# Twenty layer-norm Newton steps move from GpSimd to VectorE, in five operations for seven

## The chip, the cores and the metric

One core of a Trainium2 chip. The metric is device time in microseconds of one execution of the program. The engines are PE (matrix products), ACT (functions), DVE (vectors), POOL (GpSimd) and SP (which only issues DMAs); each works through its own instructions in the order written, and semaphores are the only tie between them.

## The reference, cut to what matters

A small transformer tower over four images, tokens of width 256, 257 of them each. A patch embedding ends in a norm without a bias; then two layers, each with an attention and a feed-forward part, and a layer norm ahead of each of the four parts:

```python
h = _L0_tok_ref(x, W, gamma)          # (h - mu) * rsqrt(var + EPS) * gamma, then the class token
h = h + _L0_attn_ref(_layernorm(h), ...)      # softmax attention, 16 heads
h = h + _L0_ffn_ref(_layernorm(h), ...)       # r * (relu(k)^2 @ W_v), token-shifted
h = h + _L1_attn_ref(_layernorm(h), ...)      # linear attention by an exponential feature map
h = h + _L1_ffn_ref(_layernorm(h), ...)       # shared expert + 2 of 8 routed experts
```

That makes (1 + 4) x 4 = 20 norms. Each needs 1/sqrt(var + EPS) of every token.

## The kernel before

The 258 padded tokens of an image lie as three tiles of 86 partitions (`X[:, b, t, :]`), so one norm's mean and variance are 86x3 numbers each (`mv`). Four stages follow one another, overlapping: the embedding and first projections (to about 66 us), the attention of layer 0 (to about 240), the feed-forward part of layer 0 with layer 1's attention and expert routing (to about 409), and the experts.

The order of work is written by hand: `timetable()` gives every step a time, `walk()` sorts by it, and every engine's program goes through the same walk and emits its part of each step. So the place of a step in the walk sets its place in an engine's queue, whatever is ready. Steps that matter here, with b for the batch and s for which of the four norms:

- `("tokd", b)` and `("st", s, b)`: DVE computes the statistics (`statistics()`, L1132 and L1135); ACT then computes an estimate of 1/sqrt by Ln and Exp (L857, L859), and POOL refines it by one Newton step (L1063 to L1074). POOL's part stands in the walk at the statistics, so it follows them as soon as POOL comes to it. It leaves `rstd` and `mrs` = -mean x rstd.
- `("tokn", b)`: DVE scales the embedding by `rstd` (`X`, L1184 and L1186). `("ln", s, b)`: ACT writes the normalised tile `xn` with `rstd` and `mrs` (L871), three instructions. Both wait on the semaphore `rstd_ok`, counted by norms. DVE has nothing to do at `ln`.
- `xt`/`xf`: PE transposes `xn` (L564), ACT and DVE copy it out as a high and a low half (`XTh`, `XTl`, or `XMh`, `XMl` ahead of the experts).
- `p1`, `p2`, `pv`: scores, their maxima on DVE (`mx`, L1209), exponentials on ACT (`P`), products. `qsplit` and `split` halve q, k and the weights into a rounded part by a cast on ACT and the rest by a subtraction on POOL (`ql`, L1097; `Wql`, `We` and others, L1079). SP stores q and k and loads the next weights only after these subtractions; loads of the head stacks (`stk`) stand in the same queue of SP.
- Layer 1: `v1` (DVE adds a bias, `v1t`, L1292), `ke` and `qe` (exponentials on ACT, `q1e`), `zn` (DVE: `zl`, `zz`, L1309, L1310), `gate` and `cwT` (the routing: ten small DVE operations, among them `glog` L1332, `gs` L1339, `gr` L1340 and comparisons of 86x192, L1346 to L1349, that end in `cw`, which PE transposes, L773).

`link(ins)` on DVE makes the next instruction wait for the one given, by a semaphore of its own.

Of the kernel before, what the change touches and what calls it, by code (L numbers as in the profile page):

```python
# [38 lines left out]
EPS = 1e-5  # L39
F32 = mybir.dt.float32  # L40
F32R = mybir.dt.float32r
ALU = mybir.AluOpType
# [120 lines left out]
def walk():  # L163

    for _, step in sorted(timetable(), key=lambda entry: entry[0]):
        yield step
    for b in range(B):
        for e in range(NE + 1):
            yield ("expert", b, e)
            if b == 0 and e + 4 <= NE:  # L170
                yield ("split", 10 + e)
# [18 lines left out]
    s for s in walk() if s[0] in FREED_BY or s[0] in V_STEPS - {"pv", "tok"})}  # L190

ST_NO = {s: n for n, s in enumerate(s for s in walk() if s[0] in ("tokd", "st"))}
XT_NO = {s: n for n, s in enumerate(s for s in walk() if s[0] == "xt")}
LN_NO = {s: n for n, s in enumerate(s for s in walk() if s[0] == "ln")}

# [13 lines left out]
def tower(nc, xp, w_tok, rows, cls_rows, consts, weights, experts, out):  # L209
# [14 lines left out]
    st = sb(ctx, "st", [TC, NC, 6])  # L224
    mv = sb(ctx, "mv", [TC, len(ST_NO), NC, 2])
    lnv = sb(ctx, "lnv", [TC, len(ST_NO), NC])
    rst0 = sb(ctx, "rst0", [TC, len(ST_NO), NC])
    nwt = sb(ctx, "nwt", [TC, len(ST_NO), NC])
    rstd = sb(ctx, "rstd", [TC, len(ST_NO), NC])
    mrs = sb(ctx, "mrs", [TC, len(ST_NO), NC])  # L230
# [123 lines left out]
    n = (size1 - 2 * n_f + sizeA - 4 * EXPERT) // EXPERT  # L354
# [39 lines left out]
    def sem(name):  # L394
        return ctx.enter_context(nc.semaphore(name))
# [7 lines left out]
    a_full, a_free = sem("a_full"), sem("a_free")  # L403
    w_hi, w_lo = sem("weights_high"), sem("weights_low")
    stats, rstd_ok, xn_ok = sem("stats_ready"), sem("rstd_ready"), sem("normalised")
    lnv_ok, rst0_ok, newton = sem("log_var_ready"), sem("rstd_estimate"), sem("newton_step")
    rot_ok, q_hi, q_lo = sem("weights_rotated"), sem("qk_high"), sem("qk_low")
    s_scr = [sem(f"qk_in_scratch{n}") for n in range(2)]
    s_stk = [sem(f"stack_in{n}") for n in range(3)]
# [416 lines left out]
    def _(act):  # L826
# [9 lines left out]
        for step in walk():  # L836
            kind = step[0]
            if kind == "split":
                p = step[1]
                n, hi, _, _ = piece(p)  # L840
# [13 lines left out]
            elif kind in ("tokd", "st"):  # L854
                n = ST_NO[step]
# [4 lines left out]
            elif kind == "ln":  # L860
                _, s, b = step
                n = ST_NO["st", s, b]
                if ln_before(step):
# [2 lines left out]
                        act.wait_ge(v_full, V_NO[last] + 1)  # L866
                    else:
                        act.wait_ge(a_full, A_NO[last] + 1)
                act.wait_ge(rstd_ok, n + 1)
                for t in range(NC):  # L870
                    ins = act.activation(xn[:, b % 2, t, :], X[:, b, t, :], ACT.Identity,  # L871
                                         bias=mrs[:, n, t:t + 1], scale=rstd[:, n, t:t + 1])
# [1 line left out]
            elif kind == "xt":  # L874
                _, s, b = step
# [9 lines left out]
            elif kind == "xf":  # L885
                b = step[1]
# [17 lines left out]
            elif kind == "z":  # L904
                b = step[1]
# [6 lines left out]
            elif kind == "kT":  # L912
                b = step[1]
# [4 lines left out]
            elif kind == "gl":  # L918
                b = step[1]
# [4 lines left out]
            elif kind in ("q", "k"):  # L924
                b, r = step[1], 2 * step[1] + (kind == "k")
# [4 lines left out]
            elif kind == "v":  # L930
                b = step[1]
# [15 lines left out]
            elif kind == "p2":  # L947
                _, i, n = step
# [15 lines left out]
            elif kind == "mix":  # L964
                b = step[1]
# [5 lines left out]
            elif kind == "r":  # L971
                b = step[1]
# [8 lines left out]
            elif kind == "fk":  # L981
                b = step[1]
# [4 lines left out]
            elif kind in ("q1", "k1"):  # L987
                b, n = step[1], int(kind == "k1")
# [8 lines left out]
            elif kind in ("qe", "ke"):  # L997
                b, n = step[1], int(kind == "ke")
# [4 lines left out]
            elif kind == "o1split":  # L1003
                b = step[1]
# [4 lines left out]
            elif kind == "xx":  # L1009
                b = step[1]  # L1010
                u = full(step)
                act.activation(XF[:, b], u[:, :, 0:TP], ACT.Copy).then_inc(a_free, 1)
            elif kind == "gate":
                b = step[1]
                act.wait_ge(v_free, FREE_NO[step] + 1)
                act.activation(ge[:, b % 2], glog[:, :, :], ACT.Exp).then_inc(ge_ok, 1)
            elif kind == "expert":
                _, b, e = step
                n = (NE + 1) * b + e
# [12 lines left out]
    @block.gpsimd  # L1032
    def _(pool):
        pool.memset(tiny[:, :], 0.0)
        pool.memset(eps[:, :], EPS).then_inc(s_set, 1)
        for n in range(2):
            ins = pool.memset(Vt[n][:, :, :, HD:32], 0.0)
        ins.then_inc(s_set, 1)
        pool.wait_ge(s_set, 2)
        for n in range(2):  # L1040
            ins = pool.memset(Vt[n][:, :, :, HD:HD + 1], 1.0)
        ins.then_inc(s_set, 1)
        pool.wait_ge(s_set, 3)

        for n in (1, 2):
            pool.memset(Qst[n][64:128].bitcast(F32), 0.0)
            ins = pool.memset(Kst[n][64:128].bitcast(F32), 0.0)
        ins.then_inc(s_set, 1)
        pool.wait_ge(s_set, 4)
        for n in (1, 2):  # L1050
            ins = pool.memset(Kst[n][96:98].bitcast(F32), 1.0)
        ins.then_inc(s_set, 1)
        pool.wait_ge(s_set, 5)
        for step in walk():
            kind = step[0]
            if step == ("split", 0):
                pool.wait_ge(s_cst, 32)
            if kind in ("tokd", "st"):

                n = ST_NO[step]  # L1060
                pool.wait_ge(rst0_ok, n + 1)
                r0, t = rst0[:, n, :], nwt[:, n, :]
                pool.tensor_tensor(t, r0, r0, ALU.mult).then_inc(newton, 1)  # L1063
                pool.wait_ge(newton, 5 * n + 1)
                pool.tensor_scalar(lnv[:, n, :], mv[:, n, :, 1], EPS, -0.5, ALU.add, ALU.mult).then_inc(newton, 1)
                pool.wait_ge(newton, 5 * n + 2)
                pool.tensor_tensor(t, t, lnv[:, n, :], ALU.mult).then_inc(newton, 1)
                pool.wait_ge(newton, 5 * n + 3)
                pool.tensor_scalar(t, t, 1.5, None, ALU.add).then_inc(newton, 1)
                pool.wait_ge(newton, 5 * n + 4)  # L1070
                pool.tensor_tensor(rstd[:, n, :], t, r0, ALU.mult)
                pool.tensor_scalar(mrs[:, n, :], mv[:, n, :, 0], -1.0, None, ALU.mult).then_inc(newton, 1)
                pool.wait_ge(newton, 5 * n + 5)
                pool.tensor_tensor(mrs[:, n, :], mrs[:, n, :], rstd[:, n, :], ALU.mult).then_inc(rstd_ok, 1)  # L1074
            elif kind == "split":
                p = step[1]
                _, hi, lo, n = piece(p)
                pool.wait_ge(w_hi, p + 1)
                pool.tensor_tensor(lo, stage[:, p % 2, 0:n], hi[:, 0:n].bitcast(F32), ALU.subtract).then_inc(w_lo, 1)  # L1079
                if p == 1:  # L1080
                    pool.tensor_scalar(neg[:, :], cc("mask"), -0.5 / HD, None, ALU.mult)
                    pool.tensor_scalar(rbd[:, :], cc("rbd"), HD ** -0.5, None, ALU.mult).then_inc(s_set, 1)
                if p == 5:
                    pool.wait_ge(s_set, 6)

                    pool.memset(cwx[:, :, :].bitcast(F32), 0.0).then_inc(s_set, 1)
                    pool.wait_ge(s_set, 7)
                    pool.memset(cwx[32:33, :, :].bitcast(F32), 1.0).then_inc(s_set, 1)
                    pool.wait_ge(s_set, 8)
            elif kind == "pv" and step in LAST:  # L1090
                _, i, g, _ = step
                pool.wait_ge(rec_ok, 2 * i + g + 1)
                pool.tensor_tensor(dre[:, :], den[:, :], rec[:, :], ALU.mult).then_inc(dre_ok, 1)  # L1093
            elif kind == "qsplit":
                r = step[1]
                pool.wait_ge(q_hi, r + 1)
                pool.tensor_tensor(ql[:, r % 2], qf[:, r % 2], qh[:, r % 2].bitcast(F32),  # L1097
                                   ALU.subtract).then_inc(q_lo, 1)
            elif kind == "osplit":
                _, i, g = step  # L1100
                q = 2 * i + g
                pool.wait_ge(o_hi, q + 1)
                pool.tensor_tensor(ol[:, q % 4, :], of[:, q % 2, :], oh[:, q % 4, :].bitcast(F32),
                                   ALU.subtract).then_inc(o_lo, 1)
            elif kind == "sq":
                b = step[1]
                pool.wait_ge(xn_ok, LN_NO["ln", 2, b] + 1)
                pool.tensor_tensor(X[:, b], X[:, b], rr("bo").unsqueeze(1).broadcast_to([TC, NC, D]),
                                   ALU.add).then_inc(bo_ok, 1)
# [3 lines left out]
    def _(dve):  # L1113
        steps = [0]

        def link(ins):

            steps[0] += 1
            ins.then_inc(dve_step, 1)
            dve.wait_ge(dve_step, steps[0])  # L1120
# [35 lines left out]
        for step in walk():  # L1156
            kind = step[0]
            if kind == "tokd":
                b, n = step[1], ST_NO[step]
# [10 lines left out]
            elif kind == "rot":  # L1170
# [7 lines left out]
                    ins = dve.tensor_tensor(wsin[:, :, even::2], wqk[:, :, 1 - even::2], sin3[:, :, even::2], ALU.mult)  # L1178
                link(ins)
                dve.tensor_tensor(wqk, wcos[:, :, :], wsin[:, :, :], ALU.add).then_inc(rot_ok, 1)  # L1180
            elif kind == "tokn":
                b, n = step[1], ST_NO["tokd", step[1]]
                dve.wait_ge(rstd_ok, n + 1)
                dve.scalar_tensor_tensor(X[:, b, 0, :], X[:, b, 0, :], rstd[:, n, 0:1], cls[0:TC, :], ALU.mult, ALU.add)  # L1184
                for t in range(1, NC):
                    ins = dve.tensor_scalar(X[:, b, t, :], X[:, b, t, :], rstd[:, n, t:t + 1], None, ALU.mult)  # L1186
# [1 line left out]
            elif kind == "st":  # L1188
                _, s, b = step
                statistics(X[:, b], ST_NO[step])  # L1190
            elif kind == "xt":
                _, s, b = step
# [4 lines left out]
            elif kind == "lat":  # L1197
                b = step[1]
# [4 lines left out]
            elif kind == "p1":  # L1203
                _, i, n = step
# [29 lines left out]
            elif kind in ("wo", "wo1"):  # L1234
                b = step[1]
# [6 lines left out]
            elif kind == "mix":  # L1242
                b = step[1]
# [12 lines left out]
            elif kind == "mixl":  # L1256
                b = step[1]
# [5 lines left out]
            elif kind == "fk":  # L1263
                b = step[1]
# [5 lines left out]
            elif kind == "fkl":  # L1270
                b = step[1]
                dve.wait_ge(ka_hi, b + 1)
                dve.tensor_tensor(kal[:, :, :], ka[:, :, :], kah[:, :, :].bitcast(F32), ALU.subtract).then_inc(ka_lo, 1)
            elif kind == "o1l":
                b = step[1]
                dve.wait_ge(o1_hi, b + 1)
                dve.tensor_tensor(o1l[:, b % 2], o1f[:, :, :], o1h[:, b % 2].bitcast(F32), ALU.subtract).then_inc(o1_lo, 1)
            elif kind == "kv":
                b = step[1]
# [7 lines left out]
            elif kind == "v1":  # L1287
                b = step[1]
# [5 lines left out]
            elif kind == "kvm":  # L1294
                b = step[1]
# [5 lines left out]
            elif kind == "z":  # L1301
                b = step[1]
# [185 lines left out]
```

## Time and profile before

| | |
|---|---|
| runs | 583.03, 585.86, 586.94 us (median 585.86) |
| the profiled execution | 584.8 us, span 583.0 us |
| busy | PE 463.4 (79%), DVE 333.4 (57%), ACT 230.6 (40%), POOL 135.2 (23%) |

The span goes from the first to the last instruction of the program; what the execution's own time has above it, 1.8 us, lies around it. Times in the rows are microseconds from the start of the span. In a timeline, a row is an instruction (or several alike, xN): start, duration, engine, line, operation, output<-inputs, shapes, and in brackets how long the engine sat idle ahead of it and what ended that.

### The profile page before, as it was taken

The page shows a single profiled execution, that of the slowest core. Times are in us where ns is not written, and L with a number is a line of the kernel's source. Part 1 is how long each engine was busy: PE and PEld are TensorE (multiplying, and loading weights), DVE is VectorE, ACT ScalarE, POOL GpSimd, SP SyncE. Part 2 cuts the span into 40 slices and gives each one's busy share as a digit, 9 for nine tenths or more (in the row PEclk, how much of TensorE's full clock was granted, in tenths as well). Part 3 has the DMA queues.
Part 4 walks back from the last instruction along what each step waited for, and adds up shares of the span by engine and source line. Part 5 has one row for each costly group of instructions (what it writes and reads, how often), then busy time and mean ns, then how long its engine had stood idle before and what let it go on. Part 6 is the DMA issues. An engine that isn't in the chain of part 4 may idle for free.

```text
span 583.0 us, 8502 instructions
## 1 busy us (share of the span) xinstructions
PE 463.4 (79%) x3252; PEld 386.9 (66%) x3252; DVE 333.4 (57%) x664; ACT 230.6 (40%) x453; POOL 135.2 (23%) x219
## 2 busy tenths in 40 slices
PE   5277488799677799685779988453899999999996
PEld 3155355466345456553769978342799999999996
DVE  4632776455454455646532746756597556655664
ACT  0322256354454355565377485422341211121111
POOL 8521603113214221312231044302461000000000
PEclk9767599579687656967869999775899999999999
DMA  8229826252551710000010011011130000000000
GB/s 238 78 74 138 142 51 104 57 66 59 90 75 38 120 55 2 2 0 1 1 56 1 2 54 56 1 54 55 50 114 1 19 2 0 19 1 2 20 1 19
DMA packets 19037, 27.90 MB, mean 48 GB/s; under 512 B 1850, under 2 KB 16730, under 8 KB 18986
## 3 DMA queue, kind: packets, MB, share of 16 engines
q1 hardware_dynamic: 18996, 27.35, 22.0%
q8 instruction: 26, 0.43, 0.3%
q14 instruction: 15, 0.12, 0.1%
HBM read 21.84 MB, written 5.28 MB: 47 GB/s over the span
## 4 chain that ended last, share of the span: by engine, by line
PE 43%; DVE 14%; ACT 4%; issue 2%; POOL 0%; DVEq 0%; ACTq 0%
PE unit L537 13%; PE unit L539 12%; PE unit L538 12%; DVE st L1132 1%; DVE ehh L1140 1%; PE unit L564 1%; ACT xn L871 1%; DVE ehl L1141 1%; DVE xm L1252 1%; DVE X L1240 1%; DVE gq L1347 1%; DVE gt L1349 1%; DVE X L1286 1%; DVE sig L1283 1%; PE unit L740 1%
## 5 line engine op out<-in xcount | busy, mean ns | idle before, releaser
L1209 DVE TENSOR_REDUCE mx<-unit 86x2 f32<-86x514 f32 x96 | 63.7, 686 | 44.3 <-PE unit L633 43.8
L1028 ACT ACTIVATE es<-unit,cst 128x258 f32<-128x258 f32 x72 | 30.3, 473 | 123.1 <-PE unit L539 123.1
L537 PE MATMUL unit<-XMh,We 128*128 128x258 f32 x256 | 72.5, 283 | 0.1
L538 PE MATMUL unit<-XMl,We 128*128 128x258 f32 x256 | 72.2, 282 | 0.0
L539 PE MATMUL unit<-XMh,We 128*128 128x258 f32 x256 | 72.1, 282 | 0.0
L633 PE MATMUL unit<-Kst,Qst 128*86 128x258 f32 x192 | 53.2, 377 | 23.4 <-DMA Kst<-qk_scratch 11.5
L956 ACT ACTIVATE P<-unit 86x516 f32<-86x516 f32 x96 | 55.1, 587 | 37.8 <-PE unit L650 37.6
L633 PEld LDWEIGHTS unit<-Kst,Qst 128*86 128x86 f32 x192 | 30.0, 200 | 50.2 <-ACT P L956 16.0
L650 PE MATMUL unit<-Qst,Kst 128*86 128x258 f32 x192 | 50.6, 356 | 11.1 <-DVE mx L1209 6.7
L1368 DVE SCALAR_TENSOR_TENSOR eg<-unit,cst,es 128x258 f32<-128x258 f32 x64 | 28.2, 482 | 46.8 <-PE unit L539 46.4
L538 PEld LDWEIGHTS unit<-XMl,We 128*128 128x128 f32 x256 | 48.5, 189 | 0.0
L537 PEld LDWEIGHTS unit<-XMh,We 128*128 128x128 f32 x256 | 48.2, 188 | 0.3 <-issue 0.3
L539 PEld LDWEIGHTS unit<-XMh,We 128*128 128x128 f32 x256 | 48.4, 189 | 0.0
L650 PEld LDWEIGHTS unit<-Qst,Kst 128*86 128x86 f32 x192 | 31.4, 197 | 21.8 <-DVE mx L1209 12.1
L660 PE MATMUL unit<-P,Vt 86*32 86x258 f32 (+1 forms) x384 | 39.9, 498 | 2.7 <-DVE of L1231 1.8
L537 PE MATMUL unit<-ehh,We 128*128 128x258 f32 x128 | 36.6, 286 | 3.3 <-DVE ehl L1141 3.3
L1093 POOL TENSOR_TENSOR dre<-den,rec 128x258 f32<-128x258 f32 x16 | 12.0, 751 | 104.8 <-ACT rec L903 104.8
L538 PE MATMUL unit<-ehl,We 128*128 128x258 f32 x128 | 36.1, 282 | 0.0
L539 PE MATMUL unit<-ehh,We 128*128 128x258 f32 x128 | 36.1, 282 | 0.0
L857 ACT ACTIVATE lnv<-mv,eps 86x3 f32<-86x3 f32 x20 | 5.9, 296 | 75.5 <-DVE mv L1135 75.5
L1079 POOL TENSOR_TENSOR We<-stage,We 128x1536 fp32r<-128x1536 f32 x8 | 28.2, 3536 | 28.5 <-ACT We L853 28.5
L564 PE MATMUL unit<-cst,xn 86*128 86x86 f32 x96 | 13.2, 288 | 24.7 <-ACT xn L871 21.1
(235 smaller groups left out, 1166.9 us busy)
## 6 DMA issues: line engine op xcount, KB each, us to landing
stage<-experts SPq DMA_DIRECT2D x9, 768.0 KB, 4.3
Qst<-qk_scratch SPq DMA_DIRECT2D x32, 129.0 KB
Kst<-qk_scratch SPq DMA_DIRECT2D x32, 129.0 KB
qk_scratch<-qh SPq DMA_DIRECT2D x8, 258.0 KB, 3.0
qk_scratch<-ql SPq DMA_DIRECT2D x8, 258.0 KB, 3.8
stage<-weights SPq DMA_DIRECT2D x3, 512.0 KB, 6.0
xps<-patches SPq DMA_DIRECT2D x4, 338.6 KB, 9.4
tower_out<-outb SPq DMA_DIRECT2D x4, 258.0 KB, 3.0
```

The costliest lines, as they stand in the source:

```text
L537: pe.matmul(dst, lh, rh, start=first, stop=False)
L538: pe.matmul(dst, lh, rl, start=False, stop=False)
L539: return pe.matmul(dst, ll, rh, start=False, stop=last)
L564: ins = pe.transpose(u[:, c, tok(t)], src[:, t, 128 * c:128 * c + 128], cc("ident")[0:TC, 0:TC])
L633: ins = pe.matmul(u[0:TC, j, 0:TP], Qst[i % 3][:, h, tok(n // 4)], Kst[i % 3][:, h, :], start=True, stop=True)
L650: ins = pe.matmul(u[0:TC, j, 0:TP], Kst[i % 3][:, h, tok(t)], Qst[i % 3][:, h, :], start=True, stop=True)
L660: ins = pe.matmul(u[32 * j:32 * j + 32, 0, 0:TP], Vt[b % 2][0:kn, t, 8 * (i % 2) + 4 * g + j, :], P[0:kn, g, 4 * t + j, :], start=t == 0, ...
L956: act.activation(P[:, g, k:k + 2, :], u[0:TC, :, 0:TP], ACT.Exp, scale=HD ** -0.5).then_inc(a_free, 1)
L1028: ins = act.activation(es[:, n % 2, m], UP_A[:, m, 0:TP], ACT.Silu, bias=cst[:, a:a + 1])
L1079: pool.tensor_tensor(lo, stage[:, p % 2, 0:n], hi[:, 0:n].bitcast(F32), ALU.subtract).then_inc(w_lo, 1)
L1209: dve.tensor_reduce(mx[:, i % 2, n // 4, a:a + 2], u[0:TC, :, 0:T], AX, ALU.max).then_inc(v_free, 1)
L1368: ins = dve.scalar_tensor_tensor(g[:, m], UP_B[:, m, 0:TP], cst[:, a:a + 1], es[:, n % 2, m], ALU.add, ALU.mult)
```

## The change

The walk gets a new step `nw` ahead of each `tokn` and each `ln`, and DVE does the Newton step there. POOL's part at `tokd` and `st` is gone. The new form computes -0.5 (var + EPS) first, ahead of the wait for ACT's estimate, and folds an addition and a sign into two operations of three operands. ACT's `ln` and DVE's `tokn` wait for the count of `nw` steps in the order of the walk.

```diff
 def walk():
     for _, step in sorted(timetable(), key=lambda entry: entry[0]):
+        if step[0] == "tokn":
+            yield ("nw", "tokd", step[1])
+        elif step[0] == "ln":
+            yield ("nw", "st") + step[1:]
         yield step
...
+NW_NO = {s[1:]: n for n, s in enumerate(s for s in walk() if s[0] == "nw")}
...
-                act.wait_ge(rstd_ok, n + 1)
+                act.wait_ge(rstd_ok, NW_NO["st", s, b] + 1)
...
-            if kind in ("tokd", "st"):
-
-                n = ST_NO[step]
-                pool.wait_ge(rst0_ok, n + 1)
-                r0, t = rst0[:, n, :], nwt[:, n, :]
-                pool.tensor_tensor(t, r0, r0, ALU.mult).then_inc(newton, 1)
-                pool.wait_ge(newton, 5 * n + 1)
-                pool.tensor_scalar(lnv[:, n, :], mv[:, n, :, 1], EPS, -0.5, ALU.add, ALU.mult).then_inc(newton, 1)
-                pool.wait_ge(newton, 5 * n + 2)
-                pool.tensor_tensor(t, t, lnv[:, n, :], ALU.mult).then_inc(newton, 1)
-                pool.wait_ge(newton, 5 * n + 3)
-                pool.tensor_scalar(t, t, 1.5, None, ALU.add).then_inc(newton, 1)
-                pool.wait_ge(newton, 5 * n + 4)
-                pool.tensor_tensor(rstd[:, n, :], t, r0, ALU.mult)
-                pool.tensor_scalar(mrs[:, n, :], mv[:, n, :, 0], -1.0, None, ALU.mult).then_inc(newton, 1)
-                pool.wait_ge(newton, 5 * n + 5)
-                pool.tensor_tensor(mrs[:, n, :], mrs[:, n, :], rstd[:, n, :], ALU.mult).then_inc(rstd_ok, 1)
-            elif kind == "split":
+            if kind == "split":
...
+            elif kind == "nw":
+                n = ST_NO[step[1:]]
+                r0, t = rst0[:, n, :], nwt[:, n, :]
+                link(dve.tensor_scalar(mrs[:, n, :], mv[:, n, :, 1], EPS, -0.5, ALU.add, ALU.mult))
+                dve.wait_ge(rst0_ok, n + 1)
+                link(dve.tensor_tensor(t, r0, r0, ALU.mult))
+                link(dve.tensor_tensor(t, t, mrs[:, n, :], ALU.mult))
+                link(dve.scalar_tensor_tensor(rstd[:, n, :], t, 1.5, r0, ALU.add, ALU.mult))
+                dve.scalar_tensor_tensor(mrs[:, n, :], mv[:, n, :, 0], -1.0, rstd[:, n, :], ALU.mult,
+                                         ALU.mult).then_inc(rstd_ok, 1)
             elif kind == "tokn":
                 b, n = step[1], ST_NO["tokd", step[1]]
-                dve.wait_ge(rstd_ok, n + 1)
+                dve.wait_ge(rstd_ok, NW_NO["tokd", b] + 1)
```

## Rows read from the trace of the kernel before

**Rows 1.** The page, part 4: the chain that ended last, shares by engine.

```profile
PE 43%; DVE 14%; ACT 4%; issue 2%; POOL 0%; DVEq 0%; ACTq 0%
```

**Rows 2.** Timeline of POOL, one undisturbed Newton step: first and last of seven.

```profile
353.85 0.19 POOL L1063 TENSOR_TENSOR nwt<-rst 86x3 f32<-86x3 f32 x1 [0.48 <-ACT rst L859]
...
355.47 0.19 POOL L1074 TENSOR_TENSOR mrs<-mrs,rstd 86x3 f32<-86x3 f32 x1
```

**Rows 3.** Timeline of DVE, small linked operations of the routing.

```profile
374.60 0.17 DVE L1340 RECIPROCAL gr<-gs 86x3 f32<-86x3 f32 x1
374.81 0.18 DVE L1341 TENSOR_TENSOR gp<-ge,gr 86x24 f32<-86x24 f32 x1
375.02 0.39 DVE L1346 TENSOR_TENSOR gq<-gp 86x192 f32<-86x192 f32 x1
```

**Rows 4.** Timeline of DVE and ACT in the startup.

```profile
18.98 0.48 DVE L1184 SCALAR_TENSOR_TENSOR X<-X,rstd,cls 86x256 f32<-86x256 f32 x1
...
22.94 1.26 DVE L1166 SCALAR_TENSOR_TENSOR X<-unit,mv,row 86x256 f32<-86x256 f32 x3
...
25.09 1.58 ACT L871 ACTIVATE xn<-X,mrs,rstd 86x256 f32<-86x256 f32 x3 [1.61 <-POOL mrs L1074]
...
42.94 1.26 DVE L1166 SCALAR_TENSOR_TENSOR X<-unit,mv,row 86x256 f32<-86x256 f32 x3
...
43.37 1.57 ACT L871 ACTIVATE xn<-X,mrs,rstd 86x256 f32<-86x256 f32 x3
...
59.72 1.26 DVE L1166 SCALAR_TENSOR_TENSOR X<-unit,mv,row 86x256 f32<-86x256 f32 x3
...
63.81 0.48 DVE L1184 SCALAR_TENSOR_TENSOR X<-X,rstd,cls 86x256 f32<-86x256 f32 x1 [2.82 <-POOL mrs L1074]
```

**Rows 5.** Timeline of ACT, DVE and POOL in the attention of layer 0.

```profile
83.58 1.57 ACT L871 ACTIVATE xn<-X,mrs,rstd 86x256 f32<-86x256 f32 x3
...
84.06 0.69 DVE L1209 TENSOR_REDUCE mx<-unit 86x2 f32<-86x514 f32 x1 [0.65 <-PE unit L633]
...
139.64 1.30 POOL L1097 TENSOR_TENSOR ql<-qf,qh 128x516 fp32r<-128x516 f32 x1
...
189.16 2.36 POOL L1079 TENSOR_TENSOR Wql<-stage,Wqh 128x1024 fp32r<-128x1024 f32 x1
```

**Rows 6.** Windows: PE, PEld, DVE, ACT, POOL busy, clock, DMA.

```profile
240.00:291.00 51.00, 35.42 (x257) 27.24 (x254) 29.22 (x64) 28.09 (x52) 12.46 (x34) 0.80 0.00 1
```

**Rows 7.** Timeline of DVE and ACT in layer 1 and the routing.

```profile
304.68 0.95 DVE L1292 TENSOR_TENSOR v1t<-unit,row 86x768 f32<-86x768 f32 x1 [3.77 <-PE unit L539]
...
304.88 1.58 ACT L871 ACTIVATE xn<-X,mrs,rstd 86x256 f32<-86x256 f32 x3
...
308.08 0.60 ACT L1002 ACTIVATE q1e<-unit 128x516 f32<-128x516 f32 x1 [1.14 <-PE unit L707]
...
337.85 0.95 DVE L1292 TENSOR_TENSOR v1t<-unit,row 86x768 f32<-86x768 f32 x1 [2.63 <-PE unit L539]
...
338.09 1.60 ACT L871 ACTIVATE xn<-X,mrs,rstd 86x256 f32<-86x256 f32 x3
...
392.70 0.17 DVE L1339 TENSOR_REDUCE gs<-ge 86x3 f32<-86x24 f32 x1 [0.29 <-ACT ge L1016]
```

**Rows 8.** Chain of waits from 291 us: start, duration, what.

```profile
338.22 1.47 ACT xn L871 x3
...
357.48 0.95 DVE v1t L1292
358.43 0.61 DVE zl L1309
...
372.84 0.18 DVE glog L1332
...
375.44 3.68 DVE gq L1347
...
394.49 3.62 DVE gt L1349
```

More of the change, by code:

```diff
@@ L405, in tower @@
     stats, rstd_ok, xn_ok = sem("stats_ready"), sem("rstd_ready"), sem("normalised")
-    lnv_ok, rst0_ok, newton = sem("log_var_ready"), sem("rstd_estimate"), sem("newton_step")
+    lnv_ok, rst0_ok = sem("log_var_ready"), sem("rstd_estimate")
     rot_ok, q_hi, q_lo = sem("weights_rotated"), sem("qk_high"), sem("qk_low")
```

## The prediction

> **What bounds the kernel now.** The page first: the chain that ended last spends 43% of the span on PE, 14% on DVE, 4% on ACT and nothing on POOL [rows 1]; these shares come to 63%, as the chain can be followed back only so far, into the last part of the attention. So the engine that loses work here is not on the path, and one that is on it for a seventh of the span gets more. Then the step itself: on an undisturbed POOL the seven operations run from 353.85 to 355.66 us, 1.81 us [rows 2]. Then small linked operations of DVE: they start 0.21 us apart although each is busy 0.17 to 0.18 [rows 3]. Then the timeline of DVE and ACT at the places where the new step lands, stage by stage [rows 4 to 7]; and last the chain over the expert routing, where DVE itself is the path for microseconds on end [rows 8]. The reader is to look each time for one thing: at what time DVE, which works in a fixed order, comes to the new place, and whether the reader of the norm (ACT's `xn`, or DVE's own `X` in `tokn`) had started by then.
>
> **The change, part by part.** *Removed:* 20 steps of seven operations from POOL. Nobody gets that time directly, since POOL has no share in the chain. *Added:* 20 steps of five operations on DVE, at 5 x 0.21 = 1.05 us each [rows 3]. The trace of before has no DVE arithmetic on three elements from SBUF but the reciprocal (0.17), so this is an estimate; from below 5 x 0.17 = 0.85, from above 5 x 0.26 = 1.3 (the spacing of POOL's operations, 1.81 / 7 [rows 2]). I take 1.05, because the spacing of 0.21 contains a wait on the engine's own semaphore just like the one that `link` puts here. The first operation needs no estimate from ACT, so the step's wait for `rst0_ok` binds only where DVE arrives before ACT's Ln and Exp of the same statistics are done; behind that wait all of DVE's later work would be queued, but at nearly all places other work of DVE lies between the statistics and the step. *Moved:* this is what matters. On POOL the step came right behind its statistics. On DVE it stands directly ahead of `tokn` or at the place of `ln` in the walk, behind everything that DVE has ahead of that place. The reader then waits for DVE to get there.
>
> Startup. `tokn 0` began at 18.98, right behind the rotation of the weights; the step is put in between: +1.05. `X` of the next batch ended at 24.20, so now 25.25; the step ends at 26.3, and `xn` starts at 26.3 where it was 25.09: 1.2 late in all, the 1.61 of waiting for POOL notwithstanding. The second `xn` began at 43.37, but DVE is in `X` until 44.20: the step ends at 45.25, +1.9 more, as PE then waits for the transposes of this very norm. Against it, `tokn 3` waited 2.82 us for POOL, where the step was queued behind another batch's step and a split; DVE ends `X` at 60.98 and could go on at 62.05, not 63.81: -1.75, of which I take 1.5, as POOL's split runs in the same stretch [rows 4]. Sum +1.6; from -0.5 (the second `xn` hidden) to +3.1 (no gain at `tokn 3`).
>
> Attention. Three norms fall among the score maxima. DVE was free at 83.41 (84.06 less 0.65 idle); the step ends at 84.46, so `xn` starts 0.9 later than 83.58 and the next `mx` 0.4 later [rows 5]. The same pattern stands three times (0,2; 0,3; 1,0). PE and ACT hand units back and forth here, so between 0.4 and 1.05 each; I take 0.8, +2.4 in all. Here the freed POOL pays: `ql` at 139.64 and `Wql` at 189.16 both started directly behind a Newton step, with no idle time before [rows 5]. SP's queue waits for both (the store of q and k, the load of the next piece of weights), and behind each of these waits stands a load of head stacks, for which PE then waits. Each can start up to 1.81 earlier, if its cast on ACT is ready, or not at all; I take 0.5 each, -1.0. Sum +1.4, from -1.5 to +3.1.
>
> From 240 to 291 us DVE is busy for 29.2 of 51.0 us [rows 6]; three steps more, 3.15 us, fit into its waits for PE, and the norms are read late there. I cost them at nothing; if the idle time is not where the steps fall, up to 1.05 each.
>
> Layer 1. `v1t` ended at 305.63, so the step ends at 306.7 and `xn` starts 1.8 later than 304.88; behind it ACT sat idle for 1.14 us before the second exponential [rows 7], which takes up part: +0.65. The pattern stands twice (2,1 and 2,2): +1.3, from 0 to 3.6. The third time there is no such gap: `v1t` ends at 338.80, the step at 339.85, and `xn`, on the chain from 338.22 [rows 7, 8], starts at 339.9 in place of 338.09: +1.8, from 0.9 (half of it found again on ACT) to 2.1. In the routing of batch 0 the chain goes from `v1t` straight into `zl` at 358.43 [rows 8]: the step stands between, +1.05. In batch 1 the same, behind `glog` at 373.02: +1.05. In batch 2 DVE waited 0.29 us for ACT's exponential ahead of `gs` [rows 7], and the step covers that: 1.05 - 0.29 = +0.75. Sum of this stretch +6.0.
>
> In batches 1 and 2 one comparison of 86x192 takes 3.68 and 3.62 us where its like takes 0.39 [rows 3, 8], because POOL's subtraction of an expert's weights runs meanwhile. With POOL free this starts up to a microsecond earlier, and DVE reaches the comparisons later. It can fall on other operations of DVE but not off the path, as DVE has work throughout; I change nothing for it, bounds -1.4 to +1 for each of the two. The Trainium skill (SBUF — State Buffer, Who interferes with whom) states that a DVE instruction with two SBUF inputs and a GpSimd instruction that reads SBUF exclude each other for a whole instruction. The trace agrees with the 3.68 beside 0.39; by that rule four of the five new operations can be held up too, which moves the stall without adding one.
>
> **Sum:** 1.6 + 1.4 + 0 + 6.0 = +9.0 us on the profiled execution of 584.8 us: 593.8 us. That execution lies 1.1 below the median of the runs shown (585.86) and inside their range, so I leave it there.
>
> **Rivals.** *Faster.* The price of the step falls from 1.81 to some 0.85 us behind the estimate (four operations at 0.21), so each norm that somebody waits for comes about a microsecond sooner. Two readers sat idle until POOL was done, for 1.61 and 2.82 us [rows 4]; if both waits went and nothing else came late, that is -4.4, 580.4 us. The point that decides: DVE must be idle when ACT's estimate lands. At `tokn 3` it is; at 43.37, 304.88, 338.09 it isn't. Chance 0.08. The Trainium skill (Perfetto Trace Analysis, Optimizing GPSIMD Operations) advises to prefer other engines, GpSimd being generally slower; at three elements the rows differ little (0.19 against 0.17), so that rule lends this case only those few tenths.
>
> *Within a per cent.* Late norms are absorbed outside DVE's own chain: PE works through other batches while ACT is late. Then only what lies on DVE remains, 1.05 + 1.05 + 0.75 in the routing, and the startup's 1.6: +4.45, 589.3 us. For it speaks the idle time of ACT [rows 7]; against it that the third `xn` is on the chain [rows 8] and ACT has no gap there. Chance 0.24.
>
> *Heavier.* The step takes 1.3 us and no idle time takes anything up in layer 1: 2 x 1.8 there, 2.1 at the third norm, 1.3 + 1.3 + 1.0 in the routing, +9.3; with 3.0 of startup and attention and 0.25 more at each of the five steps that count there, 1.25, it is +13.5, 598.3 us. What decides is whether ACT's 1.14 us of idle time is usable. Chance 0.13.
>
> **How the numbers follow.** Forecast 593.8 (590.5 to 597) has 0.55. About 1% (5.9 us) is what a measurement can tell here. Slower by over 1%: nearly all of the forecast's 0.55 and the heavier 0.13, 0.67 together; the rest of it with the second rival 0.26; faster 0.07. The range leaves out the faster case and the far edge of the heavier one: 587.0 to 598.5.
>
> **What would show it.** In the profile after: POOL without the seven groups; five DVE groups of 86x3 at 0.16 to 0.18 us; `xn` starting right behind DVE's last operation of the step, at the second, and in layer 1; `tokn 3` without its wait for POOL; the chain's `v1t`–`zl` and `glog`–`zl` with five small operations between. The prediction is wrong if `xn` starts as early as before at those places, if PE's wait for the routing weights (`cw`) does not grow, or if the new operations take another time than 0.21 apiece.

## The result and the profile after

The changed kernel takes 595.18 us (median of 6 runs, 591.12 to 595.98) where the kernel before, on the same chip, takes 585.65 (583.03 to 587.46): ratio 1.0162, 95% interval 1.0126 to 1.0197. It is 9.5 us slower; 9.0 were forecast. The profiled execution after has 591.12 us and a span of 589.3; that of before 584.8 and 583.0, so these two differ by only 6.3. Of the six executions after, two took 591.1 and 591.3 us, the profiled one among them, and four 595.1 to 596.0; no trace shows one of the four, so the stages below account for 6.3 of the 9.5 us.

The sum came out because errors in it cancelled. Cut both profiled executions at the same instructions (the start of ACT's cast into `W0h`, of `xn` of five norms, and of DVE's last `cw`; a difference within a stage doesn't depend on when the first data came in):

| stage | before | after | difference | predicted |
|---|---|---|---|---|
| cast `W0h` to `xn` (0,0) | 6.10 | 9.70 | +3.6 | +1.2 |
| to `xn` (0,2) | 58.49 | 58.98 | +0.5 | +1.2 |
| to `xn` (1,0) | 126.67 | 120.92 | -5.75 | +0.6 |
| to `xn` (2,0) | 83.04 | 82.24 | -0.8 | 0 |
| to the last `cw` | 114.21 | 122.19 | +8.0 | +6.0 |
| to the end (experts) | 175.49 | 175.91 | +0.4 | 0 |

The page's share of the chain, which answers to [rows 1], shows nothing of this; DVE has even less of it, and POOL still none:

```profile
PE 466.2 (79%) x3252; PEld 387.1 (66%) x3252; DVE 348.9 (59%) x764; ACT 231.3 (39%) x453; POOL 103.8 (18%) x79
...
PE 44%; DVE 13%; ACT 4%; issue 3%; POOL 0%; DVEq 0%; ACTq 0%
```

The first of the two lines (busy us, share of the span, instructions) has DVE's added 15.5 us and POOL's 31.4 less.

**The step itself.** Timeline of DVE in the changed kernel, first step and the `X` operations of `tokn 0` (start, us, engine, line, what), which answers to [rows 2, 4]:

```profile
19.21 0.16 DVE L1172 TENSOR_SCALAR mrs<-mv 86x3 f32<-86x3 f32 x1
19.41 0.16 DVE L1174 TENSOR_TENSOR nwt<-rst 86x3 f32<-86x3 f32 x1
...
19.98 0.16 DVE L1177 SCALAR_TENSOR_TENSOR mrs<-mv,rstd 86x3 f32<-86x3 f32 x1
20.17 0.48 DVE L1182 SCALAR_TENSOR_TENSOR X<-X,rstd,cls 86x256 f32<-86x256 f32 x1
20.58 3.28 DVE L1184 TENSOR_SCALAR X<-X,rstd 86x256 f32<-86x256 f32 x2
```

Five operations 0.19 to 0.20 us apart, 20.17 - 19.21 = 0.96 for the step (1.05 was taken). The last line is the surprise: the two `X` operations take 3.28 us. POOL and ACT at that time:

```profile
20.83 2.88 POOL L1067 TENSOR_TENSOR W0l<-stage,W0h 128x1280 fp32r<-128x1280 f32 x1 [7.55 <-ACT W0h L858]
```
```profile
29.09 1.58 ACT L876 ACTIVATE xn<-X,mrs,rstd 86x256 f32<-86x256 f32 x3 [1.74 <-DVE mrs L1177]
```

The step pushed `tokn 0` by a microsecond into POOL's subtraction of the first weights, and DVE stood until that was nearly over. `xn` starts 4.0 later than in [rows 4], 3.6 of them in this stage.

**Layer 1.** Timeline of DVE and of ACT in the changed kernel at the third norm, which answers to [rows 7, 8]; behind the step of (2,3) stands that of (3,0), and then `zl` of batch 1:

```profile
336.61 0.95 DVE L1290 TENSOR_TENSOR v1t<-unit,row 86x768 f32<-86x768 f32 x1 [2.64 <-PE unit L544]
...
338.24 0.16 DVE L1177 SCALAR_TENSOR_TENSOR mrs<-mv,rstd 86x3 f32<-86x3 f32 x1
...
339.09 0.16 DVE L1177 SCALAR_TENSOR_TENSOR mrs<-mv,rstd 86x3 f32<-86x3 f32 x1
339.17 0.68 DVE L1307 TENSOR_TENSOR zl<-zz,zr 128x516 f32<-128x516 f32 x1
```
```profile
338.50 1.58 ACT L876 ACTIVATE xn<-X,mrs,rstd 86x256 f32<-86x256 f32 x3 [1.51 <-DVE mrs L1177]
```

DVE had stood idle for 2.64 us ahead of `v1t`, with the statistics of both norms long done: the step waits for its place in the queue, not for data. `xn` starts 1.89 us behind the start of `v1t`, before it was 0.24 [rows 7]. Then PE, timeline of before and of after, the transposes of this norm:

```profile
342.60 0.67 PE L564 MATMUL unit<-cst,xn 86*128 86x86 f32 x6 [0.57 <-ACT xn L871]
```
```profile
342.98 0.67 PE L569 MATMUL unit<-cst,xn 86*128 86x86 f32 x6 [2.19 <-ACT xn L876]
```

PE waits 1.62 us longer, near the 1.8 that were forecast. But windows of PE over this stretch, before and then after (from:to, us, busy, granted clock, DMA share, GB/s), show a second bill:

```profile
341.90:343.90 2.00, 1.43 (x16) 1.00 0.00 0
343.90:345.90 2.00, 1.32 (x11) 1.00 0.26 25
345.90:347.90 2.00, 2.00 (x16) 1.00 0.87 338
```
```profile
340.60:342.60 2.00, 0.19 (x1) 1.00 0.00 0
342.60:344.60 2.00, 1.62 (x15) 0.79 0.00 0
344.60:346.60 2.00, 1.63 (x8) 0.50 0.37 62
346.60:348.60 2.00, 2.00 (x8) 0.50 0.84 335
348.60:350.60 2.00, 2.00 (x11) 0.50 0.00 0
350.60:352.60 2.00, 2.00 (x16) 1.00 0.00 0
```

Having sat idle for 2.19 us, PE runs at 0.50 (1.2 GHz) until about 350 and does 8 matmuls in 2 us where it did 16. From `v1t` of batch 2 to that of batch 3 it is now 23.69 us, before 19.63: +4.06, with the step of (3,0) in it (experiment 11 takes the two apart). PE falls once more in the routing of batch 0, where the chain `v1t`, step, `zl` [rows 8] delays `cw`. Timelines of PE, before and after:

```profile
362.61 0.39 PE L773 MATMUL unit<-cst,cw 86*8 86x86 f32 x3 [1.68 <-DVE cw L1351]
...
363.72 1.07 PE L740 MATMUL unit<-q1e,kvb 128*128 128x258 f32 x4
```
```profile
366.28 0.39 PE L778 MATMUL unit<-cst,cw 86*8 86x86 f32 x3 [2.53 <-DVE cw L1349]
...
367.39 1.73 PE L745 MATMUL unit<-q1e,kvb 128*128 128x258 f32 x4
```

After the longer wait the same four matmuls take 1.73 us instead of 1.07; the window 368 to 370 has a clock of 0.50.

**Attention.** It got shorter, not longer. PE's waits, the row of the head stacks' keys, before and after (us in total, times, longest):

```profile
PE unit L633 <- DMA Kst<-qk_scratch: 11.5, 4, 3.2
```
```profile
PE unit L638 <- DMA Kst<-qk_scratch: 5.7, 3, 2.8
```

### The profile page after: what moved, and what is told of

Its sections match the earlier page's. It is cut to its first block, busy times and chain, and to the rows that moved or that the text cites. A ratio compares the mean times of both kernels' runs of the same rounds, so it can differ in the third digit from the quotient of the medians.

```text
span 589.3 us, 8480 instructions
## 1 busy us (share of the span) xinstructions
PE 466.2 (79%) x3252; PEld 387.1 (66%) x3252; DVE 348.9 (59%) x764; ACT 231.3 (39%) x453; POOL 103.8 (18%) x79
## 4 chain that ended last, share of the span: by engine, by line
PE 44%; DVE 13%; ACT 4%; issue 3%; POOL 0%; DVEq 0%; ACTq 0%
PE unit L542 13%; PE unit L544 12%; PE unit L543 12%; DVE ehl L1129 2%; ACT xn L876 1%; PE unit L569 1%; DVE st L1120 1%; PE unit L745 1%; PE unit L665 1%; DVE gq L1345 1%; DVE ehh L1128 1%; DVE zz L1308 1%; PE unit L730 1%; DVE X L1238 1%; PE unit L720 1%
## 5 line engine op out<-in xcount | busy, mean ns | idle before, releaser
L569 PEld LDWEIGHTS unit<-cst,xn 86*128 86x128 f32 x96 | 11.1, 182 | 38.0 <-ACT xn L876 24.8
```

Of the source, the lines that this page charges most:

```text
L569: ins = pe.transpose(u[:, c, tok(t)], src[:, t, 128 * c:128 * c + 128], cc("ident")[0:TC, 0:TC])
```

## Experiments

Three explanations of the loss are set against each other: *order* (where a step stands in DVE's queue), *price* (DVE's added busy time, wherever it stands) and *lock* (what DVE's operations meet while POOL works in SBUF). Each ratio is to the kernel before, run on the same chip, with its 95% interval; the changed kernel has 1.0162. The stages are those of the table above, from one trace each. Kernels with the same code in a stage repeat well in the first (6.10, 6.10, 6.11, 6.12). In the fifth they do so only where PE's clock takes the same course (114.21 and 114.17); experiments 2 and 5 differ there by 2.0 us, 9 and 12 by 2.2, and experiment 5 shows why. The second stage differs by up to 4 us and the third by up to 5, so these two are only read over several kernels.

**1. Hold the subtraction.** On the changed kernel:

```
  pool.wait_ge(w_hi, p + 1)
+ if p == 0:
+     pool.wait_ge(tok0_ok, 1)     # third X operation of tokn 0
```

> The changed kernel, with GpSimd's subtraction for the first piece of weights (W0l) held until the three `X` operations of `tokn 0` are done. Lock theory (the two SBUF-to-SBUF `X` operations of `tokn 0` stood for 3.28 us instead of 0.61 because that subtraction ran): they take 0.6 us again, `xn` of norm (0,0) starts near 26.4 instead of 29.09, and the kernel is 2 to 2.7 us faster than the changed one (near 592.7) if nothing behind takes it back. Order theory and price theory (the loss comes from where the step stands among DVE's work, or from DVE's added 15 us of busy time as such): the first `xn` moves by less than 1 us and the time by nothing that can be measured (595.2).

591.94 us, ratio 1.0143 (1.0107 to 1.0180). Timelines of its DVE and POOL:

```profile
18.76 0.48 DVE L1185 SCALAR_TENSOR_TENSOR X<-X,rstd,cls 86x256 f32<-86x256 f32 x1
19.17 0.61 DVE L1187 TENSOR_SCALAR X<-X,rstd 86x256 f32<-86x256 f32 x2
```
```profile
19.94 2.88 POOL L1070 TENSOR_TENSOR W0l<-stage,W0h 128x1280 fp32r<-128x1280 f32 x1 [6.66 <-DVE X L1187]
```

The two operations take 0.61 again, and the first stage 7.03 us instead of 9.70: 2.67 back, +0.9 against before, which is the step alone. At the last `cw`, counted from the cast into `W0h`, the trace is 1.25 ahead of the changed kernel's, as the third stage is 3.57 longer here with the same code. Its experts then took 180.2 us where all other traces have 175.2 to 176.1: two DVE operations in a row met one of POOL's subtractions of expert weights each (3.72 and 3.96 us where 0.43 and 0.70 are usual). In the medians the gain can therefore not be told from none; in the stage it is plain.

**2. Five steps early.** On the changed kernel, in `walk`:

```
+ EARLY = {("v1", 0): [(2, 1)], ("v1", 1): [(2, 2)], ("v1", 2): [(2, 3), (3, 0)], ("v1", 3): [(3, 1)]}
- elif step[0] == "ln":
+ elif step[0] == "ln" and step[1:] not in MOVED:
      yield ("nw", "st") + step[1:]
+ for norm in EARLY.get(step, ()):
+     yield ("nw", "st") + norm
```

> The changed kernel, with the five steps of norms (2,1), (2,2), (2,3), (3,0) and (3,1) put ahead of `v1` of batches 0, 1, 2, 2 and 3, where DVE stands idle for 0.7 to 3.8 us; still five operations each, all on DVE. Order theory: `xn` of (2,1), (2,2), (2,3) starts 1.5 to 2 us sooner, `zl` of batch 0 follows `v1t` directly; layer 1 and the routing come 3 to 4 us sooner than in the changed kernel, near 591.5. Price theory (DVE's added busy time is what costs, wherever it stands): no change, 595.2. Lock theory for the routing: the two long comparisons stay at 3.5 to 3.8 us and take part of the gain back, near 593.

589.62 us, ratio 1.0096 (1.0059 to 1.0134). The fifth stage is 115.35, 6.8 less than in the changed kernel and 1.1 more than before; `v1t` to `v1t` is 19.63 again, to the hundredth. PE at the third norm and its windows (they answer to the two at half clock above):

```profile
346.85 0.67 PE L575 MATMUL unit<-cst,xn 86*128 86x86 f32 x6 [0.56 <-ACT xn L882]
```
```profile
348.10:350.10 2.00, 1.32 (x11) 1.00 0.38 41
350.10:352.10 2.00, 2.00 (x17) 1.00 0.74 295
```

The 1.1 us that stay are the two steps that were not moved, (3,2) and (3,3): from `cw` to `cw` it is 18.54 and 18.62 us, before 17.94 and 18.21. The same five operations on the same engine, a few instructions earlier in its queue, cost next to nothing. The price theory falls here.

**3. Seven on DVE.** The old seven operations in place of the five, linked where the old code waited; the first step takes 1.23 us for 0.96.

> The move without the shortening: the seven old operations on DVE, at the places where the changed kernel has its five. A step then takes some 0.95 + 2 x 0.19 = 1.33 us. Order theory: the 0.4 us counts only where DVE itself is the path or the reader waits for it (third norm, three routing steps, two or three places of the startup), so +2.0 to +2.8 against the changed kernel, near 597.6. Price theory: the loss grows as the operations do, 9.5 x 7/5 = 13.3, so +3.8, near 599.0. If the number of operations does not matter at all: 595.2.

598.68 us, ratio 1.0256 (1.0210 to 1.0301), 3.5 us more than the changed kernel by the medians, 5.5 by the ratios. Of the stages the first grew by 0.5 and the fifth by 1.0, as the order theory has it; the second took the longer of its two values (61.74; see experiment 4) and the third was 125.5. So shortening the step was worth something, between the 1.5 us of those two stages and 5.5; which theory is nearer it does not decide.

**4. The two late steps back on GpSimd.** Norms (3,2) and (3,3) keep the old code on POOL.

> The changed kernel, with the steps of norms (3,2) and (3,3) back on GpSimd in seven operations, as before the change. Order theory: in the routing of batches 1 and 2 `zl` and `gs` follow `glog` directly, 0.95 and 0.7 us sooner each, near 593.6; norms (3,2) and (3,3) come up to 1 us later, which nobody waits for. Price theory: a tenth of the loss, -0.95, near 594.2. Lock theory: the long operation of each routing (3.80 and 3.55 us) only begins at another of DVE's operations and ends with GpSimd's subtraction as before, so the 1.65 us are not gained: 595.2.

593.64 us, ratio 1.0165 (1.0123 to 1.0208): no difference to be measured. The fifth stage is 121.33, 0.9 less, about half of what the order theory gave; the long operation in each routing stood as before. Over all runs the second stage has two values, 57.7 to 59.8 and 61.1 to 61.7, also where the code in it is identical (this kernel 58.8, experiment 2 61.6): here PE has a granted clock of 0.88 from 34.8 to 38.8 us, there 0.50 from 35.3 to 39.3 for the same matmuls. This clock sorts the kernels, and it shows what the late second norm costs (us; clock over the 4 us that begin 8 us behind the start of `xn` (0,0)):

| kernels | clock | `xn` (0,0) to `xn` (0,1) | second stage |
|---|---|---|---|
| startup's steps on POOL: before, 6, 9; 12 (all but `tokn 3`) | 0.50 | 18.3 to 18.6 | 58.4 to 58.8 |
| on DVE at the changed kernel's places: 2, 3, 7, 11 | 0.50 | 20.2 to 20.6 | 61.1 to 61.7 |
| the same: after, 1, 4, 5, 10 | 0.89 to 1.00 | 18.2 to 18.8 | 57.7 to 59.8 |

With PE at 0.50 in both, the steps on DVE make the second `xn` 2.0 us later and the stage 2.9 longer. In the changed kernel's own trace an earlier rise of the clock hides this. Why it rises earlier in some executions of the same code is not shown.

**5. Both cures, all twenty steps on DVE.** Edits 1 and 2 together.

> The held W0l subtraction and the five early steps together; all twenty steps are still on DVE in five operations. Order and lock theory: the two gains stand in different stages and add up, 5.6 and about 3, so the kernel stands near 586.6, within 1% of the kernel before though DVE still does everything. Price theory: at least half of the 9.5 us must stay, 590 or more.

585.50 us, ratio 1.0015 (0.9980 to 1.0050). DVE has some 15 us more to do than before (348.9 us busy in the changed kernel, 333.4 before), and the time is the same within half a per cent: the price theory's 590 is out. The 9.5 us came from the places in the queue and from what the pushed operations met there. The twenty steps are not free all the same: by the stages the start is 0.9 longer than before and the two unmoved steps of the routing cost about 1.0 (experiment 2), while the third stage is 3.6 shorter and helps to pay for it.

The fifth stage is 117.36 here, 2.0 more than in experiment 2 with the same code and the same waits of PE (0.57 and 1.68). Windows of PE behind the third norm and behind `cw` of batch 0:

```profile
338.40:340.40 2.00, 1.43 (x16) 1.00 0.00 0
340.40:342.40 2.00, 1.32 (x9) 0.84 0.23 35
342.40:344.40 2.00, 2.00 (x9) 0.50 0.89 310
...
362.40:364.40 2.00, 2.00 (x9) 0.50 0.00 0
```

PE fell to 0.50 without a longer wait. From `v1t` of batch 2 to that of batch 3 it is 21.02 us (19.63 in experiment 2), from the first `cw` to the second 19.78 (18.54): the half clock alone costs 1.39 and 1.24. Over all traces PE fell at the third norm in four of four kernels after waits of 2.19 to 2.49 us and in one of nine (this one) after 0.56 or 0.57; behind `cw` of batch 0 in five of five after 2.53 to 2.82 and in two of nine (this one and experiment 9) after 1.68.

**6. and 7. A hold that held nothing.** Edit 6 is on the kernel before; 7 has edits 1, 2, 4 and the same hold:

```
+ if p in (8, 9):
+     pool.wait_ge(o1_lo, p - 5)
```

> The kernel before, with GpSimd's subtractions of the weights of experts 2 and 3 held until `o1l` of batches 2 and 3 is done. Lock theory: no comparison of the routing takes more than 0.4 us, 3.3 us less in each of batches 1 and 2, 6.6 less in all, near 578.5, if the held subtraction meets no other operation of the path. Rival: the routing of a batch is waited for anyway by work of PE that is late for another reason, or the experts then wait for their weights: 582 to 585.

> Held W0l subtraction, five early steps, norms (3,2) and (3,3) back on GpSimd, and the subtractions of the weights of experts 2 and 3 held until `o1l` of batches 2 and 3. Order and lock theory: 595.2 less 5.6, less 3, less 1.65 for the two late steps, less 6.4 for the two long comparisons, near 578.5. If the lock only moves to other operations: 584 to 586.

I counted one batch too low: `o1l` of batch 2 ends before the routing of batch 1 begins, so both waits were fulfilled when POOL came to them. Timelines of POOL and DVE in kernel 6, as long a comparison as in [rows 8]:

```profile
375.27 3.42 POOL L1081 TENSOR_TENSOR We<-stage,We 128x1536 fp32r<-128x1536 f32 x1
```
```profile
375.23 3.67 DVE L1349 TENSOR_TENSOR gq<-gq,row 86x192 f32<-86x192 f32 x1
```

582.08 us, ratio 0.9983 (0.9947 to 1.0018), and 586.74 us, ratio 1.0012 (0.9973 to 1.0051). They decide nothing on the lock; 6 is the kernel before once more, and 7 a second reading of experiment 5 but for its two late steps on POOL.

**8. Right behind the statistics.** On the changed kernel, each step follows its `tokd` or `st` in `walk`.

> The five operations on DVE, each step right behind its statistics instead of ahead of the reader; DVE then waits some 0.35 us for the estimate of ScalarE after each `st`. Order theory: no reader waits for DVE to come round: `xn` of (0,0) some 3 to 5 us sooner than in the changed kernel, (2,3) 4 us sooner; against it 1.3 us ahead of `gate` in two or three routings and some 0.5 in each of three places of the attention; near 590. Price theory: 595.2 or, as the waits are added, 20 x 0.35 = 7 us more.

591.47 us, ratio 1.0137 (1.0102 to 1.0173). The first stage is 6.94 and `v1t` of batch 2 to that of batch 3 19.81, so the readers there no longer wait. But DVE now waits for ACT's estimate, here in the routing of batch 2:

```profile
396.43 0.16 DVE L1172 TENSOR_TENSOR nwt<-rst 86x3 f32<-86x3 f32 x1 [0.47 <-ACT rst L862]
```

From `cw` to `cw` it is 19.1 and 19.4 us instead of 17.9 and 18.2, near the 1.3 forecast; and 2.4 are lost between `v1t` of batches 1 and 2. There `zz` and `kvb` stand behind new steps, and PE waits 1.34 and 0.87 us for them where it waited 0.06 at most before the change, at a clock of 1.00 throughout. Early enough is not as early as possible.

**9. The real hold, on the kernel before.**

```
+ if p in (8, 9):
+     pool.wait_ge(cw_ok, p - 6)
```

> The kernel before, with GpSimd's subtractions of the weights of experts 2 and 3 held until the routing weights `cw` of batches 1 and 2 are written. Lock theory: `gq` and `gt` take 0.4 us again, and behind them stand for 4 us only operations that read PSUM, which ran at their usual times beside such subtractions in the experts; 3.3 us less in each of two batches, 6.6 less in all, near 577.5. Rival: something else of the path (PE's rhythm over the batches) takes the time up: 582 or more.

576.92 us, ratio 0.9879 (0.9837 to 0.9921). Timelines of its DVE and POOL, routing of batch 1:

```profile
372.57 0.35 DVE L1349 TENSOR_TENSOR gq<-gq,row 86x192 f32<-86x192 f32 x1
...
374.12 0.18 DVE L1353 SCALAR_TENSOR_TENSOR cw<-rank,gp 86x24 f32<-86x24 f32 x1
374.99 0.41 DVE L1357 CAST cwx<-unit 8x258 fp32r<-8x258 f32 x1 [0.69 <-PE unit L773]
...
376.55 0.70 DVE L1198 TENSOR_TENSOR XMl<-unit,XMh 128x516 fp32r<-128x516 f32 x1 [0.70 <-ACT XMh L884]
```
```profile
374.44 3.44 POOL L1081 TENSOR_TENSOR We<-stage,We 128x1536 fp32r<-128x1536 f32 x1 [1.80 <-DVE cw L1353]
```

The subtraction takes as long as ever, but beside it run only operations with an input in PSUM (`unit`), at their usual times. `gq` is back at 0.35. The fifth stage is 110.17, 4.0 less. In experiment 12, with the same code there, it is 108.02, 6.2 less, near the 6.6 forecast: in 9 PE fell to 0.50 behind `cw` of batch 0, in 12 it did not. Here the lock is shown to be on the path, and to be avoidable.

**10. The same hold, all twenty steps on DVE.** Edits 1, 2 and 9.

> All twenty steps on DVE in five operations, with the held W0l subtraction, the five early steps, and the subtractions of the weights of experts 2 and 3 held until `cw` of batches 1 and 2. Lock theory: 585.5 less 3.1 and 3.2 us, near 579.2, faster than the kernel before although DVE has all the steps. Rival: 584 to 586, the two stalls were waited for anyway.

578.18 us, ratio 0.9913 (0.9878 to 0.9947), where 579.2 was forecast. The fifth stage is 108.86, 5.4 less than before the change.

**11. The third norm alone.** On the changed kernel, only the step of (2,3) moves, ahead of `v1` of batch 2.

> The changed kernel with one step moved: that of norm (2,3) ahead of `v1` of batch 2. Order theory with the clock (the late norm left PE idle for 1.8 us, and PE then ran 6 to 7 us at half clock): the stretch from `v1t` of batch 2 to that of batch 3 falls from 23.7 to below 21 us, of which 0.95 may stay for norm (3,0), and the kernel is 3 to 4 us faster than the changed one, near 591.7. Order theory without the clock: 1.8 us, near 593.4, and PE still at half clock behind `v1` of batch 2. Price theory: 595.2.

589.52 us, ratio 1.0112 (1.0060 to 1.0164). `v1t` of batch 2 to that of batch 3: 19.99 us, 3.7 less than in the changed kernel and more than twice the 1.62 that PE waited longer. PE and its windows:

```profile
344.16 0.67 PE L571 MATMUL unit<-cst,xn 86*128 86x86 f32 x6 [0.57 <-ACT xn L878]
```
```profile
345.40:347.40 2.00, 0.95 (x8) 1.00 0.23 38
347.40:349.40 2.00, 2.00 (x16) 1.00 0.91 323
```

With the wait the half clock goes too. One step of twenty accounts for 3.7 of the 8.0 us of the fifth stage.

**12. One step on DVE, nineteen on GpSimd,** with the hold of 9.

> Nineteen steps on GpSimd as before the change, that of `tokn 3` alone on DVE, and the subtractions of the weights of experts 2 and 3 held as in the run on the kernel before. Order theory: DVE is idle for 2.8 us there and GpSimd has other work queued, so this one step gains up to 1.75 us, of which attention's start gets at least 1; near 576. Rival: what follows waits for PE, not for `tokn 3`: as the kernel before with the held subtractions, 577.5.

575.83 us, ratio 0.9860 (0.9806 to 0.9915), not to be told from experiment 9 with this spread. At `tokn 3` itself it works: from the start of `X` out of PSUM to the next `X` it is 3.05 us instead of 4.1 in 9. The first of the new operations stood there for 0.94 us beside POOL's `ql`. From the second `xn` to the third it is 39.80 us, 40.32 in 9, so some 0.5 of the gain arrives there. Experiments 9 and 12 beat the kernel before by over 1%, experiment 10 by 0.9%.

## Why the prediction came out as it did

**Right.** The direction and its reason: the step's place in DVE's queue, not the price or the busy time (experiments 2, 5, 11). The step's price (0.96 for 1.05). The late second `xn`: PE waits 5.48 us for it, before 3.64, so 1.84 for 1.9. The gain at `tokn 3`, at its place: from `X` to the next `X` 2.40 us after (64.32 to 66.72), 4.09 before [rows 4], so -1.7. The stretch from 240 to 291 us, where the steps fall into DVE's idle time: stage four moved by less than it varies. The third norm's wait (1.62 for 1.8) and the chain into `zl` in the routing of batch 0: +0.85 from `v1t` to `cw`, for 1.05. The comparisons' stall moved without growing: `zz` stood 3.80 us in batch 1 and `gq` 3.55 in batch 2, for 3.68 and 3.62 before [rows 8].

**Wrong, first: the startup's first term.** "The step ends at 26.3, and `xn` starts at 26.3": it started at 29.09. The step's 0.96 us was priced as delay alone; that the delay moved `tokn 0` under POOL's subtraction was not seen, though the text names that very collision for the routing. Mis-sized by 2.4 us in the stage; experiment 1 gives 2.67 for it. The Trainium skill (SBUF — State Buffer, Who interferes with whom) states that DVE's scalar operations can contend too, with a single SBUF input, in a two-port mode, and that whoever issues first holds the ports for its whole instruction; the trace agrees, with 3.28 us beside 0.61. I had applied only the half of the rule that speaks of two SBUF inputs, and only to the new operations, not to those that they push. I had counted the four new operations with two SBUF inputs; the first, with one, is the one that took 0.94 us beside `ql` in experiment 12 for 0.16 otherwise. So semaphores are not the only tie between DVE and POOL here.

**Wrong, second: the sign in the attention.** I gave the freed POOL 0.5 us each at `ql` and `Wql`, and it is that: behind the end of ACT's cast `ql` started 0.60 us late in [rows 5], now 0.08; `Wql` 0.49, now 0.08. But the same holds for subtractions that I did not count: in the third stage the head splits `ol` at 140.90 and 191.49 (0.84 and 2.02 us, now 0.30 and 1.61), and in the second `ql` at 60.65 and `Wol` at 68.69 (0.71 and 0.90, now 0.08 both). Timelines of POOL: before, the last operation of the step and, behind `ql`, the head split; after, `ql` with POOL idle ahead of it:

```profile
139.49 0.19 POOL L1074 TENSOR_TENSOR mrs<-mrs,rstd 86x3 f32<-86x3 f32 x1
...
140.90 0.73 POOL L1103 TENSOR_TENSOR ol<-of,oh 128x258 fp32r<-128x258 f32 x1
```
```profile
143.42 1.29 POOL L1085 TENSOR_TENSOR ql<-qf,qh 128x516 fp32r<-128x516 f32 x1 [6.50 <-ACT qh L951]
144.66 0.75 POOL L1091 TENSOR_TENSOR ol<-of,oh 128x258 fp32r<-128x258 f32 x1
```

In the four kernels that keep these steps on POOL (before, 6, 9, 12) PE waits 9.4 to 13.5 us for the keys of the stacks and the third stage has 124.2 to 127.3, mean 126.4; in the nine with the steps on DVE at the changed kernel's places (after, 1 to 5, 7, 10, 11) it waits 4.3 to 9.2 and the stage has 120.9 to 125.9, mean 123.5. So -2.8 where +0.6 was forecast; the rest of the -5.75 of the two traces is scatter. The four earlier starts of that stage add up to 1.9, but each `ol` follows a `ql` or `Wql` directly, so part of the same delay is counted twice, and no run shows how much of it reaches PE. That the stage gains with these steps off POOL is shown; by which of the earlier starts, and whether the late norms cost anything here, stays open.

**Wrong, third: layer 1 mis-sized by 2 us.** Errors in opposite senses. Norms (2,1) and (2,2) cost 0.4 us each, not 0.65: `xn` waited for the step (1.56 and 1.92 us), but PE had other batches. The third norm cost 3.70 where 1.8 was put (experiment 11; 1.62 of it is PE's wait), and 0.36 more of the 4.06 stay with the step of (3,0). Batch 1 cost +1.84 where 1.05 was put: 0.60 for the step (experiment 2) and 1.24 for the half clock (experiment 5). The sum had no term for PE's clock. With the waits gone it stays at 1.00 in experiments 2 and 11 at the third norm, but not in 5: the longer wait brought the fall each time, and is not the only way to it. The forecast's other two terms came out at +0.85 (for 1.05) and +0.40 (for 0.75).

**Together:** the forecast has 2.4 too little at the start, some 3.4 too much in the attention, 2.0 too little in layer 1. In the second stage +0.5 beside the +1.2 forecast looks close, but at equal clock it is +2.9 (experiment 4). 593.8 against 595.18 is luck as to size. Of the rivals, *within a per cent* failed at its own point: PE was not busy elsewhere at the third norm. *Faster* failed as it said: DVE was not idle when the estimate landed. *Heavier* failed at the step's price and at norms (2,1) and (2,2), whose lateness was mostly taken up.

**Open:** where the gain in the attention comes from, the size of experiment 3, why PE's clock takes different courses in executions of the same code, and the 4 us between the profiled execution of the changed kernel and four of the other five.

## What to carry to other kernels

When work moves to an engine that follows a written order, look for the idle time ahead of each new place first: a step whose data is ready belongs in the last idle stretch before its reader, neither directly ahead of the reader nor directly behind its producer. Then ask which SBUF operations of GpSimd the pushed operations run into, and whether a wait of PE grows so that its clock falls; here these two cost as much as the delays themselves. And count what the relieved engine starts earlier, all of it, not two examples.

## What the runs showed of the hardware

- Beside a GpSimd subtraction of two SBUF operands, DVE's scalar multiply of 86x256 in SBUF, its cast of 128x516 and its comparisons of 86x192 with two SBUF inputs stood until it ended (3.28 for 0.61; 3.72 for 0.43; 3.67 for 0.35), while operations with one input in PSUM ran on (0.41, 0.70), and in experiment 1 so did `bn_stats` from SBUF beside `W0l`. Half a microsecond decides: `W0l` began 1.44 us behind the start of its cast in the changed kernel, 1.96 in experiment 1.
- PE fell from a granted clock of 1.00 to 0.50 after waits of 2.19 and 2.53 us, for about 7 and 3 us, and not after those of 0.57 and 1.68 at the same places before. In experiment 5 it fell after 0.57 and 1.68 too, which cost 1.39 and 1.24 us against experiment 2.
- Two subtractions put off until the routing weights are written are worth 1.2%, three quarters of what the whole change costs.
